# Graph attention with edges channels first: projection ahead of the segment sum, weights spread by TensorE

### What does this kernel compute?

```python
h = relu(graph_norm(x, ...))
xl = (h @ Wl).reshape(N, 4, 64); xr = (h @ Wr).reshape(N, 4, 64)
ee = (ea @ We).reshape(-1, 4, 64)                    # 16 attributes per edge
f = leaky_relu(xl[src] + xr[dst] + ee, 0.2)
logits = einsum('ehc,hc->eh', f, att)
a = exp(logits - segment_max(logits, dst)[dst])
alpha = a / segment_sum(a, dst)[dst]
out = segment_sum(xl[src] * alpha[:, :, None], dst)  # 4 heads
x = out.mean(axis=1) + bias
```

### What does the change do?

The gathered rows are kept in a buffer that is turned to channels first chunk by chunk (the transpose moves ahead of the norm, and one activation does scale, shift and ReLU on the way back from PSUM). The leaky ReLU is rewritten: its linear part is a product of the inputs with small precomputed weights, added in the same PSUM bank, and its ReLU part is `max(z_edge, 0) - relu(z_self)`. The softmax writes its weights to DRAM by rows of heads. In the values, the difference of source and destination, the spread of the weights of a chunk over channels, and the projection of the weighted heads to 64 channels are matmuls; the scan then runs on 64 channels, and a last matmul turns the sums back to rows, adding the base term of the destination. Loops over chunks are unrolled. The norm's row copies and the `starts` mask go; a few small products are added to the weights' setup.

```diff
 def gather_edges
-                    pool.indirect_dma_start(m["edges"][:, t, side * C:(side + 1) * C], None, table[:, :],
+                    at = t * P + side * C
+                    pool.indirect_dma_start(m["HT"][:, at:at + C], None, table[:, :],
 def gat_logits, TensorE
+            def turn(c):
+                k = c % 2
+                pe.wait_ge(m["landed"][k], GATHERED * (c // 2 + 1))
+                if c >= 2:
+                    pe.wait_ge(hidden, c - 1)
+                for j in range(CT):
+                    t = c * CT + j
+                    last = nc.tensor.transpose(turn_bank[k][:, j * P:(j + 1) * P], HT[:, t * P:(t + 1) * P], m["ident"][:, :])
+                last.then_inc(turned, 1)
+            def project(c):
+                pe.wait_ge(hidden, c + 1)
+                for f in range(2):
+                    if c:
+                        pe.wait_ge(rs, 2 * c + f - 1)
+                    nc.tensor.matmul(self_bank[f][:, :], m["wself"][:, f * P:(f + 1) * P], chunk(c),
+                                     start=True, stop=True).then_inc(zs, 1)
...
+                nc.tensor.matmul(logit_bank[c % 2][0:H, :], m["line"][:, :], EA[c % RING][:, :], start=True, stop=False,
+                                 skip_group_check=True)
+                nc.tensor.matmul(logit_bank[c % 2][0:H, :], m["linh"][:, :], chunk(c), start=False, stop=False,
+                                 skip_group_check=True)
+                for f in range(2):
+                    if c:
+                        pe.wait_ge(apart, 2 * c + f - 1)
+                    nc.tensor.matmul(edge_bank[f][:, :], m["wz"][:, f * P:(f + 1) * P], chunk(c), start=True, stop=False)
+                    nc.tensor.matmul(edge_bank[f][:, :], m["wes"][:, b, f * P:(f + 1) * P], EA[c % RING][:, :],
+                                     start=False, stop=True).then_inc(ze, 1)
+            def logits(c):
+                for f in range(2):
+                    pe.wait_ge(apart, 2 * c + f + 1)
+                    last = nc.tensor.matmul(logit_bank[c % 2][0:H, :], m["att"][:, f, :], D[c % 2][:, f, :],
+                                            start=False, stop=f == 1, skip_group_check=True)
+                last.then_inc(logit, 1)
+            turn(0)
+            for c in range(NCH):
+                if c + 1 < NCH:
+                    turn(c + 1)
+                project(c)
+                if c:
+                    logits(c - 1)
+            logits(NCH - 1)
 def gat_logits, VectorE (all that is left of it for a chunk)
+                    nc.vector.scalar_tensor_tensor(D[c % 2][:, f, :], edge_bank[f][:, :], 0.0, RS[c % 2][:, f, :],
+                                                   ALU.max, ALU.subtract).then_inc(apart, 1)
 def gat_values, TensorE
+            def part(c):
+                if c >= 2:
+                    pe.wait_ge(weighted, c - 1)
+                nc.tensor.matmul(diff_bank[c % 2][:, :], m["wdiff"][:, :], HT[:, c * CH:(c + 1) * CH],
+                                 start=True, stop=True).then_inc(apart, 1)
+                pe.wait_ge(loaded[c % RING], LOADED * (c // RING + 1))
+                for f in range(2):
+                    if c:
+                        pe.wait_ge(copied, 2 * (c - 1) + f + 1)
+                    nc.tensor.matmul(alpha_bank[f][:, :], m["wspread"][:, f, :], AL[c % RING][:, :],
+                                     start=True, stop=True).then_inc(spread, 1)
+            def unite(c):
+                pe.wait_ge(weighted, c + 1)
+                if c >= 2:
+                    pe.wait_ge(summed, c - 1)
+                for f in range(2):
+                    last = nc.tensor.matmul(unit_bank[c % 2][0:C, :], m["wout"][:, f, :], V[c % 2][:, f, :],
+                                            start=f == 0, stop=f == 1)
+                last.then_inc(united, 1)
+            def mix(c):
+                pe.wait_ge(summed, c + 1)
...
+                for j in range(CT):
+                    t = c * CT + j
+                    last = nc.tensor.matmul(row_bank[c % 2][:, j * C:(j + 1) * C], HT[:, t * P:(t + 1) * P], m["wrow"][:, :],
+                                            start=True, stop=True)
+                last.then_inc(mixed, 1)
+            part(0)
+            for c in range(NCH):
+                unite(c)
+                if c + 1 < NCH:
+                    part(c + 1)
+                if c:
+                    mix(c - 1)
+            mix(NCH - 1)
 def gat_values, ScalarE
+                for f in range(2):
+                    act.wait_ge(spread, 2 * c + f + 1)
+                    nc.scalar.activation(AS[c % 2][:, f, :], alpha_bank[f][:, :], ACT.Copy).then_inc(copied, 1)
 def gat_values, VectorE
+            def weigh(c):
+                dve.wait_ge(apart, c + 1)
+                if c >= 2:
+                    dve.wait_ge(united, c - 1)
+                dve.wait_ge(copied, 2 * c + 2)
+                nc.vector.tensor_tensor(V[c % 2][:, :, :], diff_bank[c % 2][:, :].unsqueeze(1).to_broadcast([P, 2, CH]),
+                                        AS[c % 2][:, :, :], ALU.mult).then_inc(weighted, 1)
+            def add_up(c):
...
+                nc.vector.tensor_tensor_scan(HT[0:C, first:first + CH], CB[c % RING][:, :], unit_bank[c % 2][0:C, :],
+                                             HT[0:C, first - 1:first] if c else 0.0, ALU.mult, ALU.add).then_inc(summed, 1)
...
+            weigh(0)
+            for c in range(NCH):
+                if c + 1 < NCH:
+                    weigh(c + 1)
+                add_up(c)
+                if c:
+                    put_out(c - 1)
+            put_out(NCH - 1)
```

More of the change, by code:

```diff
@@ L84, in build @@
         m["AB"] = sb("AB", [P, 2])
-        m["ABrow"] = sb("ABrow", [P, 2, 2, C])
-        m["starts"] = sb("starts", [P, TILES])
         m["stats"] = sb("stats", [P, 2 * NSUB + 1, 6])
         m["small"] = sb("small", [C, 16])
+        m["wdiff"] = sb("wdiff", [P, P])
+        m["wspread"] = sb("wspread", [P, 2, P])
+        m["wes"] = sb("wes", [P, NBLOCKS, H * C])
         weights = []
@@ L139, in build @@
                 gat_base(nc, block, held, m, b)
-                meet(nc, held, f"base{b}", block.tensor, block.scalar, block.vector)
+                meet(nc, held, f"base{b}", block.sync, block.tensor, block.scalar, block.vector)
                 gat_logits(nc, block, held, a, m, b)
-                meet(nc, held, f"logits{b}", block.tensor, block.scalar, block.vector)
+                meet(nc, held, f"logits{b}", block.sync, block.tensor, block.scalar, block.vector)
                 gat_softmax(nc, block, held, m, b)
@@ L637, in norm_coefficients @@
         stats, AB = m["stats"], m["AB"]
[L638 to L649, removed]
         @block.scalar
@@ L705, in _ @@
         nc.vector.tensor_scalar(esum[:, :], esum[:, :], 1.0 / E, None, ALU.mult).then_inc(ready, 1)
+        for h in range(H):
+            step(nc.vector.tensor_copy(m["wspread"][:, h // 2, h % 2 * C:(h % 2 + 1) * C], ident[:, h:h + 1].to_broadcast([P, C])))
+        for r, sign in enumerate((1.0, -1.0)):
+            for k in range(2):
+                step(nc.vector.tensor_scalar(m["wdiff"][r * C:(r + 1) * C, k * C:(k + 1) * C],
+                                             ident[r * C:(r + 1) * C, r * C:(r + 1) * C], sign, None, ALU.mult))
         for b, w in enumerate(weights):
-            wself, wmean, wout = w["wself"], w["wmean"], w["wout"]
+            wself, wmean, wout, wrow = w["wself"], w["wmean"], w["wout"], w["wrow"]
             step(nc.vector.tensor_tensor(wself[C:P, :], wself[C:P, :], wl2[C:P, b, :], ALU.add))
@@ L720, in _ @@
             step(nc.vector.tensor_copy(w["eem"][:, :], bank[:, 2 * b:2 * b + 2]))
+        dve.sem_inc(scaled, 1)
+        dve.wait_ge(dotted, 1)
+        for b, w in enumerate(weights):
+            step(nc.vector.tensor_scalar(w["lin0"][:, :], bank[0:H, 8 + b:9 + b], -SLOPE / (1.0 - SLOPE), None, ALU.mult))
     @block.tensor
@@ L729, in _ @@
         last.then_inc(summed, 1)
+        pe.wait_ge(scaled, 1)
+        for b, w in enumerate(weights):
+            for f in range(2):
+                last = nc.tensor.matmul(bank[0:H, 8 + b:9 + b], w["att"][:, f, :], w["eem"][:, f:f + 1],
+                                        start=f == 0, stop=f == 1)
+        last.then_inc(dotted, 1)
 def gat_base(nc, block, held, m, b):
@@ L902, in gat_logits @@
     stage = f"gl{b}"
+    RING = 4
     with ExitStack() as ctx:
[L904 to L918, removed]
+        EA = [ctx.enter_context(nc.sbuf_tensor(f"{stage}_attributes{k}", [P, CH], F32)) for k in range(RING)]
@@ new lines, in gat_logits @@
+        RS = [ctx.enter_context(nc.sbuf_tensor(f"{stage}_self{k}", [P, 2, CH], F32)) for k in range(2)]
+        D = [ctx.enter_context(nc.sbuf_tensor(f"{stage}_apart{k}", [P, 2, CH], F32)) for k in range(2)]
+        LR = [ctx.enter_context(nc.sbuf_tensor(f"{stage}_logits_row{k}", [H, CH], F32)) for k in range(2)]
```

(201 more changed lines are left out.)

274 lines of the change are left out of this document (45 added, 229 removed).

### What does the profiler show before the change?

The page is one execution under the profiler, slowest core; times in us unless marked ns, Lnnn a source line. Parts: engine busy times, 40 slices in busy tenths (PEclk is TensorE's granted clock), DMA queues, the critical chain, the costliest instruction groups (busy, mean ns, idle before and its releaser), DMA issues. The chain is left out here.

```text
span 2941.8 us, 33186 instructions
## 1 busy us (share of the span) xinstructions
PE 1796.9 (61%) x7392; PEld 1206.3 (41%) x7392; DVE 1849.8 (63%) x2611; ACT 887.1 (30%) x1482; POOL 1770.4 (60%) x1687
## 2 busy tenths in 40 slices
PE   2356995763799746799955599900045543333976
PEld 2256331211799635633311598800011123333655
DVE  8844985547999633499855999949811123332556
ACT  3324774442000002477743000012222221111544
POOL 7677777770577767777771377734567747773000
PEclk8678998886555567899977555555566665556988
DMA  7456111120111185611111011158722220012547
GB/s 248 154 176 226 33 31 29 28 28 8 29 43 45 35 350 197 227 32 32 31 28 14 20 40 45 44 204 340 302 71 55 51 35 25 32 34 91 190 159 269
DMA packets 120369, 296.39 MB, mean 101 GB/s; under 512 B 41152, under 2 KB 67528, under 8 KB 120192
## 3 DMA queue, kind: packets, MB, share of 16 engines
q1 hardware_dynamic: 44252, 129.03, 12.8%
q10 hardware_dynamic: 22964, 107.69, 10.2%
q0 software_dynamic: 53104, 59.19, 8.6%
HBM read 191.47 MB, written 110.13 MB: 103 GB/s over the span
## 5 line engine op out<-in xcount | busy, mean ns | idle before, releaser
L880 POOL DMA_INDIRECT edges<-table_x,gidx x800 | 790.9, 989 | 277.5 <-issue 263.8
L1370 POOL DMA_INDIRECT table_x<-gv_out,sidx x400 | 402.7, 1007 | 328.7 <-DVE gv_out L1332 202.4
L1285 PE MATMUL bank<-wout,gv_summed 128*128 128x64 f32 x1600 | 344.8, 405 | 13.1 <-DVE gv_summed L1324 13.1
L1285 PEld LDWEIGHTS bank<-wout,gv_summed 128*128 128x128 f32 x1600 | 327.8, 312 | 39.8 <-issue 37.4
L1112 PE MATMUL bank<-gl_z_edge,att 128*4 128x512 f32 x400 | 220.5, 688 | 133.7 <-DVE gl_z_edge L962 132.6
L1421 PE MATMUL bank<-ident,eh_gathered 128*128 128x128 f32 x200 | 47.8, 383 | 356.8 <-DMA eh_gathered<-table_h,gidx 356.8
L1370 POOL DMA_INDIRECT table_mean<-em_out,sidx x200 | 200.2, 1001 | 87.8 <-issue 62.0
L1324 DVE TENSOR_TENSOR_SCAN gv_summed<-gv_goes_on,gv_summed,bank 128x512 f32<-128x512 bf16 x200 | 244.6, 1265 | 0.0
L1396 POOL DMA_INDIRECT eh_gathered<-table_h,gidx x200 | 188.8, 944 | 70.1 <-issue 62.4
L1275 PE MATMUL bank<-ident,gv_weighted 128*128 128x128 f32 x800 | 185.8, 411 | 21.5 <-DVE gv_weighted L1315 21.5
L1541 PE MATMUL bank<-w2a,em_summed 65*128 65x65 f32 x400 | 91.8, 421 | 173.5 <-DVE em_summed L1515 173.5
(11 more groups left out here) (201 smaller groups left out, 3784.5 us busy)
## 6 DMA issues: line engine op xcount, KB each, us to landing
h_sum<-in_x SPq DMA_DIRECT2D x26, 960.0 KB, 6.3
gb_rows<-table_x ACTq DMA_DIRECT2D x26, 960.0 KB
table_x<-gb_next ACTq DMA_DIRECT2D x26, 960.0 KB, 8.5
h_more<-table_x SPq DMA_DIRECT2D x26, 960.0 KB, 8.7
edges<-table_x,gidx POOLq DMA_INDIRECT x800
gv_goes_on<-cont_row SPq DMA_DIRECT2D x100, 128.0 KB, 3.0
table_x<-h_out ACTq DMA_DIRECT2D x13, 960.0 KB, 3.8
ts_rows<-table_x ACTq DMA_DIRECT2D x13, 960.0 KB, 8.0
```

The lines of the kernel that those rows point to most:

```text
L880: pool.indirect_dma_start(m["edges"][:, t, side * C:(side + 1) * C], None, table[:, :], bass.IndirectOffsetOnAxis(ap=m["gidx"][:, t, side: ...
L1285: last = nc.tensor.matmul(banks[4 + k][:, j * C:(j + 1) * C], Y[k][:, f, j * P:(j + 1) * P], m["wout"][:, f, :], start=f == 0, stop=f == 1)
L1370: pool.indirect_dma_start(table[:, :], bass.IndirectOffsetOnAxis(ap=m["sidx"][:, t:t + 1], axis=0), OE[k][:, j, :], None, bounds_check=N - ...
```

### How fast was the old version?

| what | value |
|---|---|
| median of 3 executions | 2945.13 us (2940.56 to 2950.41) |
| the profiled execution, its time | 2943.47 us |
| its span | 2941.8 us |
| TensorE matmul busy | 1796.9 us (61%), 7392 instructions |
| VectorE busy | 1849.8 us (63%) |
| ScalarE busy | 887.1 us (30%) |
| GpSimd busy | 1770.4 us (60%), 1687 instructions |
| mean granted TensorE clock | 0.708 |

### Faster or slower?

The edit cost 12.2% of the run time.

The changed kernel takes 3305.35 us in the median of four executions (3302.33 to 3309.65), against 2945.2 us before: 1.1223 times as long, with a 95% interval of 1.1201 to 1.1246.

What follows compares the result with a forecast made beforehand. TensorE's passes were to bound the logits and a cycle through TensorE, ScalarE and VectorE the values. Logits 43 + 90, values 150 and the weights' DRAM path 4 sum to 287 us more: 3230 us, range 3110 to 3330.

Steps and rivals of the forecast that it cites:

- TensorE sets the pace of the logits throughout: Logits: ten instead of six 512-column matmuls a chunk keep TensorE the bound; blocks end 43 and 90 us later.
- The pace of a chunk of the logits: Logits on TensorE: twenty passes with four transposes make about 9.1 us a chunk, 455 us for fifty chunks.
- The start of the logits: Block 0 starts its logits near 283 us, setup growing by some 8 us; block 1 starts near 1234.
- The gather's drain: End of the logits: some 40 us of drain before; TensorE sets the pace, so a shorter drain gives nothing.
- The values turn from the scatter's pace to a cycle: Values: unite, part, ScalarE copy, weighing, unite again take 6.8 to 7 us a chunk, 75 us more per block.
- The granted clock in the values: Values: five wide matmuls a chunk should earn TensorE a high clock, unlike the 0.55 of before.
- The weights' path through DRAM: Softmax weights going through DRAM to the values: adds about 2 us a block.
- The sum: Whole kernel: 43 + 90 + 150 + 4 = 287 us more, forecast 3230 us.
- The strongest way to faster: TensorE overlaps passes better, logits stay gather-bound, values sink to the scatter's pace: 2875 us; chance of faster 0.08.

### Why was the prediction right, and where its sizes were off?

The main cause of the slowdown is TensorE's work in the logits. The stretches that hold the logits account for 199 of the 360 us, the values for 135 and the way between them for 26. The change takes 672 us of busy time off VectorE, but raises the float32 matmuls of 512 columns from six to ten a chunk, that is from twelve to twenty passes (a call stands in the profile as two instructions, called passes here). A chunk of 512 edges then takes 9.56 us of TensorE without a gap, at the full clock, where it took about 6 before while catching up (579 instructions of TensorE at 16 a chunk in 218 us). Fifty chunks are 478 us and end at 767 us in block 0, after the gather, which used to set the end and begins its last transfer at 640 us. With eight of the twenty passes left out, the logits waited for the gather again and the kernel took 3049.27 us, in a single execution, instead of 3305.35. The second cause is the order of TensorE's work in the values. There a chunk goes from TensorE over ScalarE and VectorE back to TensorE in a cycle of 6.75 us; with one swap of that order and the same work the kernel took 3176.2 us. Leaving the eight passes out and swapping the order together saved 390 us (2915.22 us), more than the 360 us that were lost.

Point by point:

- **TensorE sets the pace of the logits throughout**: right. It was busy for 450 of 450 us, and leaving out four passes a chunk took 203 us off the kernel, which is their time (2.01 us a chunk).
- **The pace of a chunk of the logits, forecast as 9.1 us**: too low; this is the term that was most off. It is 9.56 us. The forecast quoted 3.60 to 3.76 us for eight passes; that makes 9.0 to 9.4 us for twenty, and with the 0.49 us that the four transposes take, 9.5 to 9.9 us, which holds the measured pace. Its 9.1 us comes out only at 0.43 us a pass, the pace of passes that follow one another without loss; in this order five places a chunk cost another 0.1 us or so each. Over two blocks that makes 46 us.
- **The start of the logits, forecast as 283 us in block 0**: it was 286.55. The base pass ends 6.6 us later than before, where some 8 had been forecast, but the first transposes then wait 4.6 us; in block 1 they wait 4.3 us. The forecast had left these waits out. So the two blocks lost 73.6 and 125.0 us up to the softmax, where 43 and 90 had been forecast, 66 us more in all: 46 are the pace, 8 the later starts, and the rest the first chunk at the lower clock, the way from the last product to the softmax's load, and rounding.
- **The gather's drain** (what the logits still have to do after the last gather): the forecast said that a shorter drain gives nothing as long as TensorE is behind, and it gave nothing. Once eight passes were left out and TensorE kept up, the logits ended 25 us after the last gather began, where it was 39 us before (656.87 to 695.87).
- **The values turn from the scatter's pace to a cycle**: right in kind and nearly in size. The forecast was 6.8 to 7 us a chunk and 75 us a block; it was 6.75 us and 68 us a block.
- **The granted clock in the values**: forecast to rise, and it did, from 0.55 to 1.00 inside the stage. Before, TensorE ran short transposes and matmuls of 64 columns with a weight load each, and stayed near the lower of its two levels (1.2 and 2.4 GHz); after, it runs five matmuls of 512 columns a chunk, with a gap of 1.21 us in every 6.75, at the upper one.
- **The weights' path through DRAM, forecast as 2 us a block**: the way from the logits to the values grew by 12 to 13 us. From the end of the softmax's last product on VectorE to the first scatter it is 30.6 us after (814.26 to 844.82) and 18.1 before (740.91 to 759.02): the store and the meeting of the engines take 4.4 us, the first load 4.5 more, and the first spread of the weights runs at a clock of 0.50 (3.78 us for four passes, against 1.88 later). The swap in the values brought the first scatter 6 us nearer; how the rest of the 12.5 us splits was not run by itself.
- **The sum**: forecast 287 us, measured 360 us. 66 us of the difference are the logits and 22 the way into the values, less 15 from the values. The mechanism was right, and the range held the result with 25 us to spare at its upper end.
- **The strongest way to faster**, that the logits stay bound by the gather and the values sink to the scatter's pace, would have needed TensorE to work off a backlog of some 15 chunks (the gather's from 134 to 286 us, at 10 us each; some 20 in block 1) before the gather ends; at 9.56 us a chunk it could not. With eight passes a chunk left out of the logits and the order of the values swapped, that state nearly came about, at 2915.22 us; the values still took 273.9 us a block from the first scatter to the last, against 263.5 before.

The Trainium skill, FP8 and Floating Point Precision, section TensorE Precision Notes, says that true float32 goes four times through the array. The trace fits that: a call stands as two instructions of 0.43 us each, which at 2.4 GHz is about 1030 clocks for 512 columns, so four clocks a column for the call; it does not show the trips themselves. The Trainium skill, TensorE: Matmul & The Clock Gate, section Why this matters for your kernels, says that a matmul of small contraction alone takes as long as a full one, and treats one with few output columns alike. For few output columns (the 4 output channels of the logits) the trace agrees: from the start of such a call to the next start it is 0.86 to 0.95 us, and with 128 it is 0.85 to 0.97. The page's remedy, several small matmuls side by side in the array, was not tried here.

### What carries over to other kernels?

Before work is moved to TensorE, count its passes per chunk and compare them with the engine that feeds the stage, not with the engine that is relieved: a float32 product of 512 columns cost about 0.86 to 0.95 us here even where only four output channels came out or only sixteen rows held data. A stage that catches up with a feeder is held by the feeder only if it reaches it before the feeder ends; here some 15 chunks of backlog had to be worked off, and a pace of 9.56 us against the feeder's 10 never did it. When a chunk's work goes through three engines and back, draw the cycle and issue the next chunk's first half ahead of this chunk's second: that swap alone was worth 129 of 3305 us here.

### What did the runs show of the hardware beside this?

GpSimd's indirect DMAs became faster without being touched. Inside block 0's logits one of the gather took 1004 ns in the mean before (265 of them from 300 to 650 us) and 944 ns after (270 of them from 300 to 640 us); before, it also took only 943 ns under the base pass of block 1 (136 of them from 1050 to 1220 us). What goes with the slow stretch is VectorE: there it runs instructions with two inputs in SBUF (norm, leaky ReLU, difference), while in the base pass, and in the logits after, one of its two inputs is in PSUM. The trace of the kernel before shows it gather by gather, between 300 and 650 us. The 64 gathers during which VectorE ran no such instruction took 943 ns in the mean and none more than 947, also the 28 of them that ScalarE covered for more than half. The 169 that such instructions covered for more than nine tenths took 1027 ns in the mean, and 139 of them were above 960. In the same stretch after, 89 of 270 ran beside VectorE's instruction with one input in PSUM, and none of the 270 took more than 953 ns. So the slow gathers go with VectorE's instructions on two SBUF inputs. Whether these slow them alone stays open: of eleven that VectorE covered and ScalarE hardly touched, only three were above 960 ns, and no run changed VectorE's inputs alone. The gather of block 0 began its last transfer at 640.49 instead of 656.87 us.

The Trainium skill, SBUF — State Buffer, section Who interferes with whom, says that a VectorE instruction with two SBUF inputs contends with a GpSimd instruction that reads SBUF, and infers that descriptor generation is not held up by it. The 60 ns in the mean (1004 against 944) would fit the first half and speak against the second, as far as these traces go.
